# A post-norm attention and FFN layer: rope products one unit later on VectorE, and the last parts of h on ScalarE and GpSimd

## The chip, the cores and the metric

One core of one Trainium2 chip runs the whole program. The metric is the device time of one execution in microseconds; the figure for the kernel before is the median of three runs. A second source is one profiled execution, whose own time is given beside its span.

## What is computed

The input is x of 4 batches, 512 positions and 512 channels.

```python
q, k, v = x @ Wq.T, x @ Wk.T, x @ Wv.T        # 32 query heads, 8 key heads, 16 channels each
q, k = rope(q), rope(k)                       # q*cos + rotate_half(q)*sin
attn = softmax(causal(q @ k.T / 4)) @ v
x1 = layernorm(x + attn @ Wo.T)
W1, W2, W3 = [base + mean(abs(w - base)) * sign(w - base) for w, base in three pairs]
h = silu(x1 @ W1.T) * (x1 @ W3.T)             # 1792 channels
out = layernorm(x1 + h @ W2.T)
```

## The kernel before, in words

**Precision.** Matmuls that need float32 are made of three: each operand is split into a high part (a rounded copy) and a low part (what the copy lost), and `three` (L985 to L987) adds high by high, high by low and low by high. The rotated q and k are split into three bfloat16 parts, `parts[:, 0..2]`, and stacked in `Qs` and `Ks` by DMA.

**Attention** runs in sections, one for each batch and one more to finish the last, and a section has eight stages, one for each key head. A section handles batch `cur`, finishes `prev` and prepares `nxt`. A stage has eleven units, n = 0 to 10, and every engine's program walks through them in order. For each unit TensorE computes scores of the stage's head (`pass1`, L1084), VectorE takes their negated row maxima (`maxima`, L836, from PSUM), TensorE computes the shifted scores of the head two stages back (`pass2`, L1101 and L1103), ScalarE takes their exponentials (`exp_unit`, L618), and TensorE multiplies by V (`pv`, L1111) at units 0, 2, 6 and 9. `pass1` has two PSUM banks: unit n waits on `p1_free` until the maxima of unit n-2 are done. `pass2` waits on `exped` in the same way, three banks deep. `pv` of a head's first key tile (unit 6) waits for `o_out`, ScalarE's copy of the previous head's output (L625, at unit 4).

**The projection** of one 128-row tile of q, k or v is spread over units 3, 5, 7 and 8 of some stages (`project`, L985 to L987 on `wqH`). Stages 1, 2, 4, 5 and 6 project tiles of q or k (`ROPES`), stage 0 one of v; in section 3 only stages 0 to 2 project. That makes 17 rope tiles in the sections, and three more before them. In stages 4 to 7 of sections 1 to 4 the output projection of the previous batch (`project_out`, L985 to L987 on `woH`) runs too: in stages 4 to 6 at units 7, 9 and 10, in stage 7 at units 1 to 3. VectorE adds its result to y (`add_out`, L857) at unit 1 of the stage after, and in stage 7 at unit 4 too. Projections, transposes and output projections take turns in two PSUM banks: each waits on `g_free` until the use before the last is released. The uses of a stage are numbered maxima, projection, turn of V, output; in stage 7 output comes first. So the output projection of stage 7 waits for the rope products of stage 6.

**One rope tile**: VectorE multiplies the tile by cos (`rope_products` with i = 0, L824) after unit 9's maxima, one half by sin (i = 1, L826) after unit 10's, the other half by sin (i = 2, L828) after unit 0's in the next stage, which releases the bank. Product 0 waits for `lo_out` of the tile before. GpSimd adds them (L494), ScalarE makes the high part at its unit 3 (L606), GpSimd the remainder (L498), ScalarE the middle part at its unit 7 (L610), GpSimd the low part (L502). SyncE sends each part by DMA (L358) and in the same order also the transposed maxima (`max_copy`, L844 on VectorE after unit 3's maxima, then the DMA of L406), the output head (L430) and its return (L438, L439). ScalarE's `high` waits until the DMAs of the tile before have left `parts`.

**The FFN** goes through 14 row tiles of W1, W3 and W2 and for each through the four batches: 56 units, two tiles to a pair, TensorE working on `gate_up` of unit n+1 (24 matmuls) and then `down` of unit n (12 matmuls). `silu` on VectorE is four instructions: hb (L719, after ScalarE's sigmoid L571), hf (L722), the high part hH (L724) and the low part hL (L726), whose end releases `down(n)`, on `h_out`. `accumulate` (L733) adds the four results of `down` to y. In the last four units VectorE also takes each batch's statistics (`norm`, L739 to L748), ScalarE takes the square root (L575, another function table than the sigmoid's), GpSimd the shift (L560), ScalarE normalizes the batch (L579); for the last batch VectorE does half (L753). `norm(b)` writes `mean` only after batch b-1 is normalized.

The order within a unit, and which statement stands at which unit, is written out by hand:

```python
if st and n == 0 and sec.use("project", st - 1) and st - 1 in ROPES:      # L903
    rope_products(ROPES[st - 1] + b * N_ROPE, sec.use("project", st - 1), 2)
if st and n == 1 and sec.use("turn", st - 1):                              # L905
    turn_copy(TURN[st - 1], sec.use("turn", st - 1))
```

Of the kernel before, what the change touches and what calls it, by code (L numbers as in the profile page):

```python
# [30 lines left out]
ALU = mybir.AluOpType  # L31
# [127 lines left out]
def layer(nc, xt, x, wqkv, wo, wall, cos, sin, ident, identf, mask, out):  # L159
    with ExitStack() as top:  # L160
        def sem(name):
            return top.enter_context(nc.semaphore(name))
# [58 lines left out]
        gu_done = sem("gu_done")  # L221
        sig_out = sem("sig_out")
        h_out = sem("h_out")
        y_done = sem("y_done")
        y_free = sem("y_free")
        fchain = sem("fchain")
# [23 lines left out]
        def turn_bank(n):  # L250

            return n % 2

        TURN_X1 = (3, 4, 6, 7, 9, 10)
        FIRST_PAIR = (0, 1, 2, B, B - 1, B + 1, B + 2, B + 3)
# [5 lines left out]
        with ExitStack() as ctx:  # L261
# [68 lines left out]
            with nc.Block() as block:  # L330
# [142 lines left out]
                def _(pool):  # L473
                    def weight_diff(it, par):
                        pool.wait_ge(w_in[par], (it + 1) * 48)
                        for t in range(3):
                            w = Wr[par][:, t]
                            pool.tensor_tensor(w[:, 0], w[:, 0], w[:, 1], ALU.subtract).then_inc(w_diff, 1)  # L478
# [76 lines left out]
                    with pool.Fori(1, PAIRS) as it:  # L555
                        weight_diff(it, 0)
                        weight_diff(it, 1)
                    for b in range(B):
                        pool.wait_ge(std2_out, b + 1)
                        pool.tensor_tensor(shift[:], mean[:], rs[:], ALU.mult).then_inc(shift2_out, 1)  # L560

                @block.scalar
                def _(act):
# [18 lines left out]
                    def pair(it, first, last):  # L582
                        for u in range(UNITS):
                            i, b = u // B, u % B
                            if not (last and u == UNITS - 1) and not (first and u == 0):
                                sigmoid(it * UNITS + u + 1, (u + 1) % 2)
                            if first and u in (1, 2):
                                for n in range((B - 1) * KT + 2 * u - 2, (B - 1) * KT + 2 * u):
                                    turned_high(n)
                            if b < 3 and not (last and i == 1) and not (first and i == 0):  # L590
                                sign(it * 6 + 3 * i + 3, (i + 1) % 2, b)
                            if last and i == 1:
                                for done in {0: (), B - 1: (B - 2, B - 1)}.get(b, (b - 1,)):
                                    std(done)
# [103 lines left out]
                def _(dve):  # L698
# [18 lines left out]
                    def silu(n, par):  # L717
                        dve.wait_ge(sig_out, n + 1)
                        a = flink(dve.tensor_tensor(hb[:], PS[:, 2 * par, :], sg[:, par], ALU.mult))  # L719
                        dve.wait_ge(fchain, a)  # L720
                        dve.wait_ge(gu_done, n * 2 + 2)
                        a = flink(dve.tensor_tensor(hf[:], PS[:, 2 * par + 1, :], hb[:], ALU.mult))  # L722
                        dve.wait_ge(fchain, a)
                        a = flink(dve.tensor_copy(hH[:, par], hf[:]))  # L724
                        dve.wait_ge(fchain, a)
                        dve.tensor_tensor(hL[:, par], hf[:], hH[:, par].bitcast(F32), ALU.subtract).then_inc(h_out, 1)  # L726
# [161 lines left out]
                    def section(sec):  # L888
                        b = sec.b
                        full = sec.prev and sec.nxt  # L890
                        if full:
                            links[:] = [b * CH_SECTION + (CH_FIRST - CH_SECTION), 0]
                        elif sec.prev:
                            links[:] = [CH_FIRST + CH_SECTION * (b - 1), 0]
                        for st in range(NKV):
                            g = (b * NKV + st, st) if sec.cur else None
                            t = sec.tile(st, 4)
                            if not sec.cur and st == 0:
                                coefficients()
                            for n in range(NU):  # L900
                                if g:
                                    maxima(g, n)
                                if st and n == 0 and sec.use("project", st - 1) and st - 1 in ROPES:  # L903
                                    rope_products(ROPES[st - 1] + b * N_ROPE, sec.use("project", st - 1), 2)
                                if st and n == 1 and sec.use("turn", st - 1):  # L905
                                    turn_copy(TURN[st - 1], sec.use("turn", st - 1))

                                at = {1: (st - 1, 0), 2: (st - 1, 1)}
                                if st == NKV - 1:
                                    at[4], at[5] = (st, 0), (st, 1)  # L910
                                if n in at and sec.use("out", at[n][0]):
                                    of = at[n][0]
                                    (add_out, statistics)[at[n][1]](b - 1, of - OUT_STEP, sec.use("out", of))
                                    if not sec.cur and n == 2 and of < OUT_STEP + 2:
                                        weights(3, 1, of - OUT_STEP)
                                if n == (4 if st == 7 else 3) and sec.use("max", st):
                                    max_copy(sec.behind(st, 1), sec.use("max", st))
                                if n == 4 and t:
                                    dve.wait_ge(den_in, t[0] * 16 + 16)
                                    dve.wait_ge(o_norm, t[0] + 1)  # L920
                                    dve.reciprocal(inv[:], den[:]).then_inc(den_inv, 1)
                                if not sec.cur and st == 0 and n == TURN_X1[0]:
                                    means()
                                if not sec.cur and st < 2 and n in TURN_X1:
                                    turned_low(6 * st + TURN_X1.index(n))
                                if not sec.cur and st == 1 and n in (5, 8):
                                    weights(0, 0, n // 3 - 1)
                                if not sec.prev and st == 1 and n in (2, 4, 6, 8):
                                    k = n // 2 - 1
                                    if k == 0:  # L930
                                        dve.wait_ge(wo_in, 16)
                                    a = link(dve.tensor_copy(woH[:, k], raw_o[:, k]))
                                    dve.wait_ge(chain, a)
                                    dve.tensor_tensor(woL[:, k], raw_o[:, k], woH[:, k].bitcast(F32), ALU.subtract
                                                      ).then_inc(wsplit, 1)
                                if sec.nxt and (st, n) in SPLIT_X:
                                    for k in SPLIT_X[st, n]:
                                        high_x(b + 1, k)
                                use = sec.use("project", st)
                                if n in (9, 10) and use and st in ROPES:  # L940
                                    rope_products(ROPES[st] + b * N_ROPE, use, n - 9)
                                if n == 9 and use and st not in ROPES:
                                    dve.wait_ge(g_done, use[0] + 1)
                                    dve.tensor_copy(vT[:], g_bank(use[1])).then_inc(g_free, 1)
                            if not sec.cur and st == 1:
                                weights(0, 0, 2)
                            if not sec.cur and st == 3:
                                begin_ffn()
                            if st == NKV - 1 and sec.prev:
                                dve.wait_ge(std_out, b)  # L950
                                for t in (2, 3):
                                    yt = y[:, (b - 1) * QT + t, :]
                                    dve.tensor_scalar(yt, yt, mv[:, t, 0:1], rs[:, t:t + 1], ALU.subtract,
                                                      ALU.mult).then_inc(x1_out, 1)
                        assert not full or links[1] == CH_SECTION
# [291 lines left out]
```

## Time and profile before

| | |
|---|---|
| median of 3 runs | 980.52 us (980.4 to 981.2) |
| the profiled execution: time, span | 985.8 us, 984.0 us |
| TensorE matmul busy | 896.1 us (91%) |
| VectorE busy | 717.0 us (73%) |
| ScalarE, GpSimd busy | 359.4 us (37%), 259.1 us (26%) |
| mean granted TensorE clock | 0.967 of full speed |
| first unit of attention to start of the FFN | about 34 to 497 us |

Busy shares are averages over stages with different limits; TensorE's matmuls are pipelined, so that it counts as busy where it is not at its peak. A time in a row is counted from the start of the span, and all rows below come from that one execution.

### The profile page before, as it was taken

Reading aid. Unit: us, or ns where it says so; the run is one execution under the profiler, and the core shown is the slowest. Engines: PE = TensorE matmul, PEld = TensorE weight load, DVE = VectorE, ACT = ScalarE, POOL = GpSimd, SP = SyncE. Lnnn points to the kernel's source line nnn. Section 1 sums busy time; section 2 is a strip of 40 time slices with the busy share of each in tenths; the row PEclk is TensorE's granted clock in tenths of the full one; section 3 lists DMA queues with packets and bytes.
Section 4 is the critical chain, followed back from the end, with each engine's and each line's share of the span. In section 5 each row is a group of like instructions: output and inputs, shape, how many; then the busy total and the mean of one; then the engine's idle time right before and its main releaser. Section 6 shows DMA issues by size and latency. Waiting matters only on the chain.

```text
span 984.0 us, 15539 instructions
## 1 busy us (share of the span) xinstructions
PE 896.1 (91%) x5186; PEld 608.6 (62%) x5186; DVE 717.0 (73%) x1888; ACT 359.4 (37%) x689; POOL 259.1 (26%) x323
## 2 busy tenths in 40 slices
PE   4488998899998999899898999999999999999993
PEld 3244444455443545444477888888888888888882
DVE  7687775757776766766558878777877787777777
ACT  3136655654765556654932111111111111111134
POOL 2136525744366442411331110111001100110000
PEclk9679998999999999999999999999999999999997
DMA  7937785854667532520340111011101110110004
GB/s 204 165 91 199 220 224 160 179 139 117 144 176 187 140 91 67 112 59 26 130 162 7 58 65 65 1 64 64 64 0 64 64 64 0 64 64 0 1 17 155
DMA packets 49692, 95.28 MB, mean 97 GB/s; under 512 B 11424, under 2 KB 25760, under 8 KB 48608
## 3 DMA queue, kind: packets, MB, share of 16 engines
q1 hardware_dynamic: 49632, 94.53, 34.7%
q8 instruction: 32, 0.52, 0.2%
q14 instruction: 28, 0.23, 0.1%
HBM read 66.72 MB, written 14.02 MB: 82 GB/s over the span
## 4 chain that ended last, share of the span: by engine, by line
PE 71%; DVE 12%; DMA 7%; issue 5%; SPq 2%; ACT 2%; POOL 1%; ACTq 0%; DVEq 0%; POOLq 0%
PE PS L985 18%; PE PS L987 17%; PE PS L986 17%; PE PS L1084 6%; PE PS L1111 5%; DVE masked L836 5%; PE PS L1101 4%; PE PS L1103 2%; DMA o_dram<-Oe 1%; DMA xraw<-xt 1%; SPq L358 1%; DMA Qs<-parts 1%; DVE rp L828 1%; DMA Qs<-masked 1%; DVE y L733 1%
## 5 line engine op out<-in xcount | busy, mean ns | idle before, releaser
L836 DVE CUSTOM_DVE_ANT_0 masked<-PS,mkw 128x384 bf16<-128x384 f32 (+3 forms) x512 | 230.6, 485 | 114.8 <-PE PS L1084 111.7
L618 ACT ACTIVATE Pt<-PS 128x512 f32<-128x512 f32 (+1 forms) x352 | 190.8, 562 | 162.4 <-PE PS L1103 140.6
L1084 PE MATMUL PS<-Ks,Qs 96*128 96x384 bf16 (+3 forms) x512 | 135.5, 317 | 47.0 <-DVE negM L836 32.1
L985 PE MATMUL PS<-XH,WH 128*128 128x512 f32 x448 | 174.5, 390 | 3.0 <-DVE XL L791 3.0
L986 PE MATMUL PS<-XL,WH 128*128 128x512 f32 x448 | 174.3, 389 | 0.0
L987 PE MATMUL PS<-XH,WL 128*128 128x512 f32 x448 | 174.3, 389 | 0.0
L571 ACT ACTIVATE sg<-PS 128x512 f32<-128x512 f32 x56 | 33.6, 600 | 373.7 <-PE PS L987 373.7
L1101 PE MATMUL PS<-Qs,Ks 99*128 99x256 bf16 (+3 forms) x512 | 141.3, 309 | 3.1 <-ACT Pt L618 1.8
L733 DVE TENSOR_TENSOR y<-PS,y 128x512 f32<-128x512 f32 x224 | 138.7, 682 | 0.0
L478 POOL TENSOR_TENSOR Wr<-Wr 128x512 f32<-128x512 f32 x42 | 54.1, 1316 | 308.0 <-DMA Wr<-wall 308.0
L1084 PEld LDWEIGHTS PS<-Ks,Qs 96*128 96x128 bf16 x512 | 41.8, 100 | 149.5 <-DVE negM L836 100.7
L1111 PE MATMUL PS<-Pt,V 128*32 128x512 f32 (+3 forms) x1024 | 97.0, 452 | 6.3 <-ACT Oe L625 3.8
L1103 PE MATMUL PS<-idb,mkw 128*128 128x128 bf16 x512 | 101.0, 223 | 0.0
L985 PEld LDWEIGHTS PS<-XH,WH 128*128 128x128 f32 x448 | 84.1, 188 | 21.0 <-DVE XL L791 3.7
L987 PEld LDWEIGHTS PS<-XH,WL 128*128 128x128 f32 x448 | 84.1, 188 | 17.5
L986 PEld LDWEIGHTS PS<-XL,WH 128*128 128x128 f32 x448 | 84.1, 188 | 17.5
L985 PE MATMUL PS<-WH,hH 128*128 128x512 f32 x224 | 87.4, 390 | 0.9 <-DVE y L733 0.9
L722 DVE TENSOR_TENSOR hf<-PS,hb 128x512 f32<-128x512 f32 x56 | 38.7, 692 | 67.8 <-PE PS L987 67.6
L987 PE MATMUL PS<-WH,hL 128*128 128x512 f32 x224 | 87.2, 389 | 0.0
L986 PE MATMUL PS<-WL,hH 128*128 128x512 f32 x224 | 87.1, 389 | 0.0
L511 POOL TENSOR_TENSOR co<-co 128x512 f32<-128x512 f32 x42 | 54.0, 1287 | 63.9 <-DMA co<-wall 63.9
L1103 PEld LDWEIGHTS PS<-idb,mkw 128*128 128x128 bf16 x512 | 51.4, 100 | 24.7 <-issue 3.0
(108 smaller groups left out, 1233.3 us busy)
## 6 DMA issues: line engine op xcount, KB each, us to landing
co<-wall SPq DMA_DIRECT2D x42, 512.0 KB, 5.7
Wr<-wall SPq DMA_DIRECT2D x42, 512.0 KB, 4.7
Qs<-parts SPq DMA_DIRECT2D x90, 128.0 KB, 4.0
o_dram<-Oe SPq DMA_DIRECT2D x32, 256.0 KB, 3.4
Oc<-o_dram SPq DMA_DIRECT2D x16, 256.0 KB
y<-x SPq DMA_DIRECT2D x4, 1024.0 KB, 8.6
Inv<-inv_dram SPq DMA_DIRECT2D x16, 256.0 KB
xraw<-xt SPq DMA_DIRECT2D x14, 256.0 KB, 4.4
```

Source lines behind the costliest of these rows:

```text
L478: pool.tensor_tensor(w[:, 0], w[:, 0], w[:, 1], ALU.subtract).then_inc(w_diff, 1)
L511: pool.tensor_tensor(co[:, c % 2, 0], co[:, c % 2, 0], co[:, c % 2, 1], ALU.subtract).then_inc(co_diff, 1)
L618: act.activation(Pt[:, t % 2, h:h + m, P * t:S], PS[:, BANKS_P2[(g[0] * NU + n) % 3], 0:m * w].rearrange("p (m w) -> p m w", m=m), ACT.Exp ...
L733: dve.tensor_tensor(yt, PS[:, BANK_Y + t, :], yt, ALU.add).then_inc(y_free, 1)
L836: least = dve.tensor_tensor_reduce(masked[:, (g[0] * NU + n) % 2, i * w:(i + 1) * w], bank, mkw[:, S - w:S], -1.0, -MASKED, ALU.add, ALU.m ...
L985: pe.matmul(dst, stH, moH, start=(k == 0), stop=False)
L986: pe.matmul(dst, stH, moL, start=False, stop=False)
L987: return pe.matmul(dst, stL, moH, start=False, stop=(k == n - 1))
L1084: last = pe.matmul(bank[:, i * w:(i + 1) * w], Qs[0:ROWS, GH * g[1] + h0 + i, P * t:P * (t + 1)], Ks[0:ROWS, g[1], 0:w], start=True, stop= ...
L1101: pe.matmul(bank[:, i * w:(i + 1) * w], Ks[0:ROWS + 3, g[1], P * t:P * (t + 1)], Qs[0:ROWS + 3, GH * g[1] + h0 + i, P * t:S], start=True, ...
L1103: last = pe.matmul(bank[:, i * w:i * w + P], mk, idb[:], start=False, stop=True)
L1111: last = pe.matmul(PS[32 * h:32 * (h + 1), BANK_O, P * t:S], V[:, t, g[1], :], Pt[:, t % 2, h, P * t:S], start=(t == 0), stop=(t == QT - 1 ...
```

## The change

It does two things. In the stages' loop on VectorE the products i = 0, 1, 2 of each of the 17 rope tiles come after the maxima of unit 10, of unit 0 and of unit 1 of the next stage, where they came after those of units 9, 10 and 0. The three tiles before the sections stay as they are. And for FFN units 53, 54 and 55 (`SHARED`, the last weight tile with batches 1 to 3) `silu` ends with hf; ScalarE then makes hH right after that unit's sigmoid and GpSimd makes hL, and `h_out` is raised by GpSimd. GpSimd's third one stands between the shifts of batch 0 and batch 1.

```diff
+        SHARED = tuple(range(PAIRS * UNITS - B + 1, PAIRS * UNITS))
@@ gpsimd
+                    def low_h(i):
+                        par = SHARED[i] % 2
+                        pool.wait_ge(h_high, i + 1)
+                        pool.tensor_tensor(hL[:, par], hf[:], hH[:, par].bitcast(F32), ALU.subtract).then_inc(h_out, 1)
+
+                    low_h(0)
+                    low_h(1)
                     for b in range(B):
                         pool.wait_ge(std2_out, b + 1)
                         pool.tensor_tensor(shift[:], mean[:], rs[:], ALU.mult).then_inc(shift2_out, 1)
+                        if b == 0:
+                            low_h(2)
@@ scalar, pair
                                 sigmoid(it * UNITS + u + 1, (u + 1) % 2)
+                            if last and it * UNITS + u + 1 in SHARED:
+                                act.wait_ge(hf_out, SHARED.index(it * UNITS + u + 1) + 1)
+                                act.activation(hH[:, (u + 1) % 2], hf[:], ACT.Copy).then_inc(h_high, 1)
@@ vector, silu
+                        if isinstance(n, int) and n in SHARED:
+                            dve.wait_ge(h_out, n + 2)
+                            dve.tensor_tensor(hf[:], PS[:, 2 * par + 1, :], hb[:], ALU.mult).then_inc(hf_out, 1)
+                            return
@@ vector, section
-                                if st and n == 0 and sec.use("project", st - 1) and st - 1 in ROPES:
-                                    rope_products(ROPES[st - 1] + b * N_ROPE, sec.use("project", st - 1), 2)
+                                if st and n in (0, 1) and sec.use("project", st - 1) and st - 1 in ROPES:
+                                    rope_products(ROPES[st - 1] + b * N_ROPE, sec.use("project", st - 1), n + 1)
...
-                                if n in (9, 10) and use and st in ROPES:
-                                    rope_products(ROPES[st] + b * N_ROPE, use, n - 9)
+                                if n == 10 and use and st in ROPES:
+                                    rope_products(ROPES[st] + b * N_ROPE, use, 0)
```

## Rows read from the trace of the kernel before

**Rows 1.** Busy time by stretch: PE, PEld, DVE, ACT, POOL, then granted clock, DMA share, GB/s.

```profile
307.00:311.00 4.00, 3.45 (x20) 1.67 (x21) 3.44 (x20) 1.46 (x3) 3.34 (x6) 0.69 0.98 179
...
497.00:946.00 449.00, 446.53 (x1977) 369.30 (x1977) 340.26 (x561) 59.95 (x103) 53.15 (x42) 1.00 0.13 47
```

**Rows 2.** Who waited for whom, 30 to 440 us: total, times, longest.

```profile
PE PS L1084 <- DVE negM L836: 30.0, 50, 1.5
```

**Rows 3.** Timeline of VectorE, section 2, stage 1, after units 9 and 10: start, duration.

```profile
277.31 0.69 DVE L824 TENSOR_TENSOR rp<-PS,cs 128x512 f32<-128x512 f32 x1
278.53 0.69 DVE L836 CUSTOM_DVE_ANT_0 masked<-PS,mkw 128x512 bf16<-128x512 f32 x1 [0.53 <-PE PS L1084]
```

**Rows 4.** Timeline of VectorE: what a product takes of its stream.

```profile
57.51 0.69 DVE L824 TENSOR_TENSOR rp<-PS,cs 128x512 f32<-128x512 f32 x1
58.11 0.68 DVE L836 CUSTOM_DVE_ANT_0 masked<-PS,mkw 128x512 bf16<-128x512 f32 x1
...
242.00 0.08 DVE L836 DVE_READ_ACCUMULATOR2_ANT negM<- 128x1 f32 x1
242.11 0.69 DVE L828 TENSOR_TENSOR rp<-PS,sn 64x512 f32<-64x512 f32 x1
242.83 0.42 DVE L836 CUSTOM_DVE_ANT_0 masked<-PS,mkw 128x256 bf16<-128x256 f32 x1
```

**Rows 5.** Timelines of VectorE and TensorE, section 1, stage 6, units 1 to 5.

```profile
227.74 0.69 DVE L857 TENSOR_TENSOR y<-PS,y 128x512 f32<-128x512 f32 x1
...
228.48 0.50 PE L985 MATMUL PS<-xH,wqH 128*128 128x512 f32 x1
...
230.44 0.34 PE L1084 MATMUL PS<-Ks,Qs 96*128 96x384 bf16 x1 [0.53 <-DVE negM L836]
```

**Rows 6.** Timelines of TensorE and VectorE, section 1, stage 7, unit 1.

```profile
242.85 0.50 PE L985 MATMUL PS<-woH,OH 128*128 128x512 f32 x1 [0.29 <-DVE rp L828]
...
243.53 0.69 DVE L857 TENSOR_TENSOR y<-PS,y 128x512 f32<-128x512 f32 x1
```

**Rows 7.** Timelines of VectorE and TensorE, section 2, stage 2, units 1 to 3.

```profile
282.34 0.42 DVE L848 COPY V<-PS 128x256 f32<-128x256 f32 x1
...
282.90 0.47 PE L985 MATMUL PS<-xH,wqH 128*128 128x512 f32 x1
```

**Rows 8.** The chain that ended last (SPq), and timelines of ScalarE and TensorE, stages 2 and 3.

```profile
284.19 0.80 SPq L406
...
298.19 0.63 ACT L606 ACTIVATE parts<-rp 128x512 bf16<-128x512 f32 x1 [1.14 <-DMA Qs<-parts]
...
299.74 0.64 PE L1111 MATMUL PS<-Pt,V 128*32 128x512 f32 x4 [1.61 <-ACT Oe L625]
```

**Rows 9.** Timeline of VectorE, FFN units 52, 53 and 55.

```profile
938.02 0.69 DVE L722 TENSOR_TENSOR hf<-PS,hb 128x512 f32<-128x512 f32 x1 [1.44 <-PE PS L987]
...
946.18 0.69 DVE L722 TENSOR_TENSOR hf<-PS,hb 128x512 f32<-128x512 f32 x1 [1.47 <-PE PS L987]
...
962.64 0.66 DVE L719 TENSOR_TENSOR hb<-PS,sg 128x512 f32<-128x512 f32 x1
...
964.07 0.43 DVE L724 CAST hH<-hf 128x512 fp32r<-128x512 f32 x1
...
965.14 2.48 DVE L733 TENSOR_TENSOR y<-PS,y 128x512 f32<-128x512 f32 x4
```

**Rows 10.** Timeline of ScalarE: a table switch; normalizing batch 0; sigmoid of unit 55.

```profile
253.20 1.28 ACT L618 ACT_TABLE_LOAD   x1
254.50 1.58 ACT L618 ACTIVATE Pt<-PS 128x512 f32<-128x512 f32 x3
...
954.71 2.94 ACT L579 ACTIVATE y<-y,few 128x512 f32<-128x512 f32 x4 [0.32 <-POOL few L560]
...
959.71 0.60 ACT L571 ACTIVATE sg<-PS 128x512 f32<-128x512 f32 x1 [0.77 <-PE PS L987]
```

**Rows 11.** One line of the kernel: GpSimd's subtraction of a high part; min, median, max ns.

```profile
L544 POOL TENSOR_TENSOR OL<-Oc,OH x16: 1259/1277/1354, 151.9 to 509.3; 128x512 fp32r<-128x512 f32 x16
```

More of the change, by code:

```diff
@@ L223, in layer @@
         h_out = sem("h_out")
+        hf_out = sem("hf_out")
+        h_high = sem("h_high")
         y_done = sem("y_done")
```

## The prediction

> **What bounds the kernel now.** I read the page's span and busy shares first, then busy time by stretch. In the FFN TensorE is busy for 446.53 of 449 us at full clock [rows 1]; there a change on VectorE is worth nothing until the last units. In attention the waits show TensorE and VectorE in a tight exchange: TensorE's scores (`pass1`) waited 50 times for maxima, 30.0 us in all [rows 2]. So where VectorE does its extra work matters there. The timelines of the single stages then say which part of a stage has room. Ahead of unit 10's maxima VectorE still idles 0.53 us after product 0 [rows 3]: that product costs nothing where it stands. From unit 0 to unit 5 of a stage it is more often TensorE that waits for VectorE; the stages below are taken one kind at a time.
>
> **The price of a product.** Product 0 takes 0.60 us of VectorE's stream (57.51 to 58.11), and a product of half the rows 0.83 us (242.00 to 242.83) [rows 4], of which 0.11 is the start after the maxima's last readout. The number of instructions does not change. What changes is that the free slot between units 9 and 10 is given up and one of 0.83 us is opened between units 1 and 2. In between, product 0 stands where product 1 was (up to 0.2 us shorter) and product 1 where product 2 was (the same). In stages where units 0 and 1 were late because of VectorE, they come up to 0.2 us earlier; everything from unit 2 on comes 0.6 to 0.83 us later.
>
> **Stages 5 and 6 of sections 1 and 2 (four times).** At unit 1 VectorE goes from the last readout to `add_out` at 227.74, and TensorE's projection starts at 228.48 as soon as that has released its bank (227.74 + 0.69 + 0.05). Product 2 put ahead of it makes it 0.83 us later. The maxima of units 2 and 3 move with it, and TensorE's unit 5, which waited 0.53 us for them, too [rows 5]. The waits don't add, they are one shift: **0.83 x 4 = 3.3 us**. Below, it is bounded by nothing (if TensorE were late for another cause), above by 0.83 each.
>
> **Stage 7 of sections 1 and 2 (twice).** The output projection at unit 1 waits for the bank that product 2 of stage 6 releases: it started at 242.85 after an idle 0.29 us [rows 6]. In the changed order the maxima of unit 1 come first, which ended in a readout at 243.53 (there `add_out` starts), and product 2 ends at 243.53 + 0.11 + 0.69 = 244.33. TensorE starts at 244.38, 1.53 us later, and its four parts of the projection at units 1 to 3 are all behind it: **1.5 x 2 = 3.1 us**. This is the largest single shift, and the one that is queued on TensorE itself: `pass1` and `pass2` of the next units stand behind the waiting matmul.
>
> **Stages 2 and 3 of sections 1 to 3 (three pairs).** The copy of V at 282.34 releases the bank of the projection at 282.90 [rows 7]. It comes 0.83 - 0.2 = 0.6 us later. The copy of the transposed maxima, behind unit 3, comes as much later, and with it the DMA of SyncE's line 406 at 284.19, behind which stand the DMAs of the rope parts of this tile, the head's output and its return. At their end ScalarE waits in stage 3 for `parts` to be free (1.14 us, until 298.19), and TensorE waits 1.61 us for the copy that is behind it on ScalarE [rows 8]. So in stage 3 TensorE has 1.6 us of room for a delay of its own, and what counts is the chain's 0.6: **0.6 x 3 = 1.9 us**. Bounds: 0.2 each if the DMAs absorb most of it, 1.4 each if in the other runs this DMA wait isn't there and both stages pay their own.
>
> **Section 0 (five tiles)** has no output projection, so no such bank wait; VectorE is the later one in part of the stages, as in rows 7. I have 0.6 us for stages 2 and 3 together and little for the others, and what DMA waits follow can swallow some. Bounds 0 and 5 x 0.83 = 4.2; I take **1.0 us**, nearer to the first, since most of these stages have a larger room at units 4 to 6.
>
> The rest of the rope chain moves 1.3 to 1.5 us later (a set of maxima plus a product). GpSimd's addition, the remainder and the low part, ScalarE's high part at unit 3, and SyncE's DMAs of the parts follow. On ScalarE the high part had some 0.7 us of room, so exponentials behind it come about 0.7 late, no more than TensorE itself by then. I cost this at nothing; if the cover is gone it is 0.7 us for a stage. Its upper bound is in the range.
>
> **The tail.** From unit 53's hf on, VectorE has no pause: hH and hL of a unit take 1.07 us (964.07 to 965.14 [rows 9]). Taking them off three units frees 3.2 us, but not 3.2 us of time. TensorE brings unit 54 at its pace: hf went from 938.02 to 946.18, 8.16 us a unit, so hf of unit 54 can't start before 954.34 [rows 9]. ScalarE copies it at 955.1 (0.63 us by the like copy in [rows 8]), and only then loads the square root's table. The added wait holds the whole normalizing of batch 0 behind it: load 1.28, root and GpSimd's shift some 0.5, four tiles 2.94, load of the sigmoid's table 1.28 [rows 10]: 955.74 + 1.28 + 0.53 + 2.94 + 1.28 = 961.8, where the sigmoid of unit 55 had started at 959.71. It ends at 962.4, so hb of unit 55 starts at 962.47, against 962.64 before [rows 9]. Nearly all that was won until then is lost to this wait. What stays is this 0.17, hH and hL of the last unit, 1.07, and one start of about 0.1: **1.3 us less**. GpSimd's low part takes 1.28 us [rows 11]: hf 963.86, copy 964.6, low part 965.9. `down(55)` started at 965.97 before and starts at about 966.05; its last result comes before VectorE asks for it, after the third batch's statistics. Bounds: a gain of 2.5 us if the sigmoid isn't held up, a loss of 1 us.
>
> The switch of tables is 1.28 us with 0.02 to the next instruction (253.20 to 254.50 [rows 10]). The Trainium skill (ScalarE: Activation LUTs, "What ACT_TABLE_LOAD costs") gives the load the same 1.28 us, but adds a drain of about 1.38 to every switch. The trace shows no such drain. By the page the chain above, with its two switches, would be an estimated 2.8 us longer.
>
> **Sum.** 3.3 + 3.1 + 1.9 + 1.0 - 1.3 = 8.0 us more. The profiled execution takes 985.8 us, 5.3 above the median; with the change I expect about 993.8 in a profile and 980.5 + 8.0 = **988.5 us** as a median. A measurement of this kernel tells about 0.2% (2 us) from no change.
>
> **Rivals.**
> - *More than the shifts.* After pauses of TensorE its clock falls: behind the 1.61 us wait [rows 8] it was granted 0.69 of full speed over 4 us, most of them at 1.2 GHz instead of 2.4, which loses 1.2 us [rows 1]. Three more such stretches and pairs of stages that pay twice give 988.5 + 3.7 = 992. Against it: the waits get longer by less than 1.6 us each. 16%.
> - *Dear switches.* Each of the two table switches ahead of the sigmoid of unit 55, which copying unit 54's h now holds up, costs 1.3 to 1.4 us more than in rows 10, and all of VectorE's last part waits for it: 991.3. Rows 10 speak against it. 1%. This is what the Trainium skill's drain (ScalarE: Activation LUTs, "What ACT_TABLE_LOAD costs") would do here.
> - *Half of it.* DMA waits and room that I didn't follow take up part: stages 7 and half of the rest, 984.5. For it: in stage 3 I saw such room. 12%.
> - *No change.* TensorE's waits only change place, and the tail gives 1.3: within 2 us of 980.5. Against it: in rows 5 and 6 it already waits, and nothing behind stands idle. 4%. That the edit doesn't act can be excluded: 53 to 55 are units of the last pair, where n is a plain number.
> - *Faster.* Product 0 holds back unit 10's maxima (it may have to wait for `lo_out` there), and moving it lets them start up to 0.60 us earlier. If that happens in at least half of the 17 stages and carries through to unit 2, it outweighs the product there. With 0.2 each and the tail, 980.5 - 3.4 - 1.3 = 975.8. It decides where VectorE has no idle time ahead of unit 10; rows 3 show 0.53 us of idle time instead. 7%.
> - The forecast itself, 986 to 991: 60%.
>
> The range, 984 to 993, leaves out the last two and the edges. Slower 0.89, same 0.04, faster 0.07.
>
> **What would show it.** Stage 7's first output projection waits about 1.8 us for L828 instead of 0.29. Maxima of unit 2 start 0.6 to 0.8 us later in their stages, and TensorE's waits for maxima at units 4 and 5 grow; in all, waits of L1084 and L985 for VectorE grow by 5 to 8 us. VectorE's idle time ahead of unit 10 grows by about 0.6 in each rope stage. In the tail hb of unit 55 waits about 1.1 us for the sigmoid, and 1.3 us are won from there. Wrong would be: L985 in stage 7 not later, or stages 5 and 6 of equal length.

## The result: slower by about 10 us, and the profile after

| | before | after |
|---|---|---|
| median of 10 runs on the same chip | 977.83 us (976.17 to 982.92) | 989.79 us (984.85 to 992.27) |
| ratio, 95% interval | | 1.0102 [1.0077, 1.0126] |
| profiled execution: time, span | 985.8, 984.0 us | 988.79, 986.6 us |

The ratio is worth 10.0 us, with an interval of 7.5 to 12.3 us; the two medians lie 12.0 us apart. The experiments below are compared by their ratios. All ten runs of the changed kernel lie within the range forecast, 984 to 993. But the profiled executions differ by 2.6 us of span alone. The one of before was slower than all ten of its timed runs: in section 1, which has output projections and loads side by side, its stages 1 and 4 took 17.9 and 18.3 us where those of the changed kernel took 13.3 and 14.6. So the two spans can't be subtracted, and the 993.8 us that the forecast gave for a profile, 985.8 + 8.0, was built on that slow execution. I compared stage by stage; a stage runs from its first score matmul to that of the next stage.

The page of the changed kernel, its first lines:

```profile
span 986.6 us, 15539 instructions
...
PE 897.4 (91%) x5186; PEld 607.4 (62%) x5186; DVE 713.2 (72%) x1882; ACT 361.7 (37%) x692; POOL 263.5 (27%) x326
```

VectorE is 3.8 us less busy (717.0 before), mostly the six instructions that it no longer has, and the kernel is slower. The busy shares say nothing of this change.

The waits of TensorE from 30 to 444 us, changed kernel: total, times, longest. L1104 and L1005 are the scores and the first matmul of a projection (L1084 and L985 before), L848 is product 2, L868 the copy of V, L877 `add_out`.

```profile
PE PS L1104 <- DVE negM L856: 27.3, 44, 1.6
...
PE PS L1005 <- DVE rp L848: 3.6, 2, 1.8
PE PS L1005 <- DVE y L877: 3.3, 4, 0.8
...
PE PS L1005 <- DVE V L868: 2.2, 4, 0.6
```

Before, the same view had 30.0 us in 50 waits for maxima [rows 2] and, of the other three, only this:

```profile
PE PS L985 <- DVE rp L828: 0.6, 2, 0.3
```

TensorE's waits for a bank of a projection went from 0.6 to 9.1 us. They are two, four and four waits: two stages 7, four stages 5 and 6, four stages 2.

Next the same places as in the rows of before. VectorE and TensorE of the changed kernel, section 1, stage 6, units 1 to 5 [rows 5]:

```profile
225.58 0.68 DVE L848 TENSOR_TENSOR rp<-PS,sn 64x512 f32<-64x512 f32 x1
226.30 0.69 DVE L877 TENSOR_TENSOR y<-PS,y 128x512 f32<-128x512 f32 x1
...
227.04 0.50 PE L1005 MATMUL PS<-xH,wqH 128*128 128x512 f32 x1 [0.82 <-DVE y L877]
...
229.00 0.34 PE L1104 MATMUL PS<-Ks,Qs 96*128 96x384 bf16 x1 [0.53 <-DVE negM L856]
```

Product 2 stands ahead of `add_out`, and the projection behind it waits 0.82 us. The wait for maxima at unit 5 is still 0.53 us, as it was: the delay shows once, where it starts. Section 1, stage 7 [rows 6]:

```profile
242.19 0.69 DVE L848 TENSOR_TENSOR rp<-PS,sn 64x512 f32<-64x512 f32 x1
...
242.93 0.50 PE L1005 MATMUL PS<-woH,OH 128*128 128x512 f32 x1 [1.81 <-DVE rp L848]
```

The output projection waits 1.81 us where it waited 0.29. Section 2, stages 1 and 2 [rows 3, 7]:

```profile
278.61 0.69 DVE L856 CUSTOM_DVE_ANT_0 masked<-PS,mkw 128x512 bf16<-128x512 f32 x1 [1.13 <-PE PS L1104]
...
283.01 0.42 DVE L868 COPY V<-PS 128x256 f32<-128x256 f32 x1
283.49 0.50 PE L1005 MATMUL PS<-xH,wqH 128*128 128x512 f32 x1 [0.56 <-DVE V L868]
```

Ahead of unit 10 VectorE idles 1.13 us instead of 0.53: the slot that product 0 left is not used by anyone. In stage 2 the copy of V comes 0.6 us later than before, counted from the stage's start (278.87 here, 278.80 before), as forecast.

The three stages by stretch: start and end, length, busy time of PE, PEld, DVE, ACT and POOL, granted clock, DMA share, GB/s. First stage 6 and 7 of section 1 and stage 7 of section 2 of the kernel before:

```profile
224.93:240.71 15.78, 14.99 (x106) 8.08 (x105) 10.66 (x39) 8.70 (x18) 8.12 (x11) 1.00 0.40 124
240.71:254.30 13.59, 12.24 (x95) 6.10 (x94) 10.77 (x43) 8.16 (x14) 3.96 (x5) 1.00 0.33 68
354.18:367.76 13.58, 12.23 (x94) 6.08 (x94) 10.76 (x43) 8.16 (x14) 3.96 (x5) 1.00 0.34 67
```

and of the changed kernel:

```profile
222.66:239.27 16.61, 15.01 (x106) 8.08 (x106) 10.75 (x39) 8.81 (x18) 8.12 (x11) 1.00 0.38 117
239.27:254.37 15.10, 12.24 (x94) 6.09 (x94) 11.64 (x44) 8.16 (x14) 3.96 (x5) 1.00 0.31 62
356.64:373.24 16.60, 13.74 (x95) 6.69 (x95) 11.64 (x44) 8.16 (x14) 3.96 (x5) 0.90 0.29 55
```

Stage 6 is 0.83 us longer. Stage 7 of section 1 is 1.51 us longer at full clock. Stage 7 of section 2 is 3.02 us longer, and there the granted clock is 0.90: part of the stretch was at 1.2 GHz, so that TensorE is busy for 1.5 us more with the same matmuls. That is the part that the forecast's sum does not have.

The tail of the changed kernel, VectorE [rows 9] and ScalarE [rows 10] (L740 is hf, L735 hb, L768 the reciprocal of a batch's statistics, L602 the new high part, L588 the root, L592 normalizing, L584 the sigmoid). VectorE starts with hf of unit 53 and ends with the last reciprocal:

```profile
950.24 0.69 DVE L740 TENSOR_TENSOR hf<-PS,hb 128x512 f32<-128x512 f32 x1 [1.45 <-PE PS L1007]
...
958.40 0.69 DVE L740 TENSOR_TENSOR hf<-PS,hb 128x512 f32<-128x512 f32 x1 [0.54 <-DVE hb L735]
...
966.47 0.69 DVE L735 TENSOR_TENSOR hb<-PS,sg 128x512 f32<-128x512 f32 x1 [1.02 <-ACT sg L584]
...
979.85 0.18 DVE L768 RECIPROCAL few<-few 128x4 f32<-128x4 f32 x1
```

```profile
959.12 0.63 ACT L602 ACTIVATE hH<-hf 128x512 fp32r<-128x512 f32 x1 [2.90 <-DVE hf L740]
959.77 1.28 ACT L588 ACT_TABLE_LOAD   x1
961.07 0.20 ACT L588 ACTIVATE few<-few 128x4 f32<-128x4 f32 x1
961.59 2.94 ACT L592 ACTIVATE y<-y,few 128x512 f32<-128x512 f32 x4 [0.31 <-POOL few L571]
964.54 1.28 ACT L584 ACT_TABLE_LOAD   x1
965.83 0.60 ACT L584 ACTIVATE sg<-PS 128x512 f32<-128x512 f32 x1
```

The last reciprocal of the kernel before:

```profile
977.20 0.18 DVE L748 RECIPROCAL few<-few 128x4 f32<-128x4 f32 x1
```

The copy of unit 54's h stands ahead of the root's table, and VectorE waits 1.02 us for the sigmoid of unit 55 behind it. The last reciprocal comes 979.85 - 950.24 = 29.61 us after the start of unit 53's hf; before it was 977.20 - 946.18 = 31.02 [rows 9]. So the tail gains 1.4 us. Both table loads start within 0.02 us of the end of the instruction ahead of them, and the next instruction starts within 0.02 us behind them; the drain of 1.38 us that the Trainium skill (ScalarE: Activation LUTs, "What ACT_TABLE_LOAD costs") adds to a switch isn't seen here either.

### The profile page after: what moved, and what is told of

Same layout as the page of the kernel before. It is cut to its first block, busy times and chain, and to the rows that moved or that the text cites. A ratio compares the mean times of both kernels' runs of the same rounds, so it can differ in the third digit from the quotient of the medians.

```text
span 986.6 us, 15539 instructions
## 1 busy us (share of the span) xinstructions
PE 897.4 (91%) x5186; PEld 607.4 (62%) x5186; DVE 713.2 (72%) x1882; ACT 361.7 (37%) x692; POOL 263.5 (27%) x326
## 4 chain that ended last, share of the span: by engine, by line
PE 70%; DVE 13%; DMA 5%; issue 5%; ACT 3%; SPq 2%; POOL 1%; ACTq 0%; POOLq 0%; DVEq 0%
PE PS L1005 18%; PE PS L1006 17%; PE PS L1007 17%; PE PS L1131 6%; PE PS L1104 6%; DVE masked L856 5%; PE PS L1121 4%; PE PS L1123 2%; DVE rp L846 1%; DVE rp L848 1%; DMA Qs<-parts 1%; SPq L362 1%; DMA o_dram<-Oe 1%; ACT Pt L634 1%; DMA xraw<-xt 1%
## 5 line engine op out<-in xcount | busy, mean ns | idle before, releaser
L1005 PE MATMUL PS<-XH,WH 128*128 128x512 f32 x448 | 174.6, 390 | 2.2 <-DVE XL L811 2.2
L1104 PE MATMUL PS<-Ks,Qs 96*128 96x384 bf16 (+3 forms) x512 | 134.8, 316 | 44.7 <-DVE negM L856 29.4
L584 ACT ACTIVATE sg<-PS 128x512 f32<-128x512 f32 x56 | 33.6, 600 | 368.6 <-PE PS L1007 368.6
L482 POOL TENSOR_TENSOR Wr<-Wr 128x512 f32<-128x512 f32 x42 | 54.1, 1314 | 308.5 <-DMA Wr<-wall 308.5
L1104 PEld LDWEIGHTS PS<-Ks,Qs 96*128 96x128 bf16 x512 | 41.6, 99 | 149.0 <-DVE negM L856 98.5
L1131 PE MATMUL PS<-Pt,V 128*32 128x512 f32 (+3 forms) x1024 | 99.3, 461 | 4.4 <-ACT Oe L641 3.0
L1005 PEld LDWEIGHTS PS<-XH,WH 128*128 128x128 f32 x448 | 84.1, 188 | 20.5 <-DVE XL L811 2.9
L1005 PE MATMUL PS<-WH,hH 128*128 128x512 f32 x224 | 87.5, 391 | 0.8 <-POOL hL L565 0.8
L742 DVE TENSOR_TENSOR hf<-PS,hb 128x512 f32<-128x512 f32 x53 | 36.6, 691 | 65.6 <-PE PS L1007 65.5
L1123 PEld LDWEIGHTS PS<-idb,mkw 128*128 128x128 bf16 x512 | 51.4, 100 | 24.3 <-issue 2.8
```

The source lines that it names most:

```text
L1005: pe.matmul(dst, stH, moH, start=(k == 0), stop=False)
L1104: last = pe.matmul(bank[:, i * w:(i + 1) * w], Qs[0:ROWS, GH * g[1] + h0 + i, P * t:P * (t + 1)], Ks[0:ROWS, g[1], 0:w], start=True, stop= ...
L1123: last = pe.matmul(bank[:, i * w:i * w + P], mk, idb[:], start=False, stop=True)
L1131: last = pe.matmul(PS[32 * h:32 * (h + 1), BANK_O, P * t:S], V[:, t, g[1], :], Pt[:, t % 2, h, P * t:S], start=(t == 0), stop=(t == QT - 1 ...
```

## The experiments

All ratios are against runs of the kernel before on the same chip, with a 95% interval. The three questions: what is each part of the change worth, is TensorE's clock what made stage 7 dearer than its shift, and does the mechanism work in the other direction?

**e1: the rope products alone.** The three edits to the tail are left out.

> Only the rope products are moved; the last units of h stay on VectorE. Theory of the shifts: 9.3 us slower than before (3.3 in stages 5 and 6, 3.1 in stage 7, 1.9 in stages 2 and 3, 1.0 in section 0), so a ratio near 1.0095, slower than the whole change by 1.3 us. In the profile stages 5 and 6 of sections 1 and 2 are 16.6 us long instead of 15.8, and the tail is as before. Rival, that much of the loss is the new code at the end: then this is clearly less than 1.010 and the tail alone is slower than before. Rival, the clock: the loss goes with a lower mean granted clock and the stages at full clock have kept their length.

990.69 us, ratio 1.0122 [1.0085, 1.016], 11.9 us where 9.3 was expected. The rope part is the whole loss. Stages 5 and 6 take 16.60 or 16.61 us, four times of four.

**e2: the tail alone.** The rope products are as before.

> Only the last three units of h are shared out; the rope products stand where they stood. Theory: 1.3 us faster than before (ratio 0.9987), with hf of unit 53 to VectorE's last reciprocal 29.6 us instead of 31.0, and a wait of some 1 us of hb of unit 55 for the sigmoid. Rival, that the three removed pairs of instructions are worth their full 3.2 us: ratio 0.9967 and 27.8 us.

975.5 us, ratio 0.9989 [0.9967, 1.001]. The interval can't tell it from no change; the trace can: the tail takes 29.61 us from hf of unit 53 to the last reciprocal, as in the changed kernel, and the stages are those of before. It is a gain of 1.4 us.

**e3: only the tile of stage 6 later**, so only stage 7 (and its like in section 0) gets the late products.

```diff
-if st and n == 0 and sec.use("project", st - 1) and st - 1 in ROPES:
-    rope_products(..., 2)
+if st and n in (0, 1) and sec.use("project", st - 1) and st - 1 in ROPES and (st == 7 or n == 0):
+    rope_products(..., n + 1 if st == 7 else 2)
...
-if n in (9, 10) and use and st in ROPES:
-    rope_products(..., n - 9)
+if n in (9, 10) and use and st in ROPES and (st < 6 or n == 10):
+    rope_products(..., 0 if st == 6 else n - 9)
```

> Only the tile of stage 6 has its products later (its last product stands in stage 7), in sections 0 to 2. Theory of the bank: 1.5 us in stage 7 of sections 1 and 2 each, TensorE's first output projection of stage 7 waits 1.8 us for the last product, 3.1 to 3.9 us in all (ratio 1.0035). Rival, that it is only the later maxima that cost (0.83 a stage, and in stage 7 they have room): 0 to 1 us, since VectorE idles there at unit 4.

983.55 us, ratio 1.0065 [1.0041, 1.0088], 6.3 us: about twice what the two shifts of 1.5 us give, and more than was expected. Stage 7 of section 1 and of section 2 by stretch:

```profile
236.93:255.06 18.13, 15.28 (x95) 7.64 (x94) 11.64 (x44) 8.15 (x14) 3.96 (x5) 0.81 0.25 51
353.24:368.34 15.10, 12.24 (x94) 6.09 (x94) 11.64 (x44) 8.16 (x14) 3.97 (x5) 1.00 0.32 61
```

and TensorE in the first of them, behind the pause:

```profile
240.58 0.79 PE L985 MATMUL PS<-woH,OH 128*128 128x512 f32 x1 [1.81 <-DVE rp L828]
```

The pause is the same 1.81 us as in the changed kernel, but here the first matmul behind it takes 0.79 us instead of 0.50, and the stage is 4.5 us longer than before: 1.5 of shift and 3.0 of a lower clock. Over the three kernels with this pause (changed, e1, e3) there are six such stages: 15.10, 16.60, 18.06, 16.60, 18.13 and 15.10 us. The clock fell in four of them; the mean of the six is 16.60, which is 3.0 us over the 13.58 of before. Twice that is 6.0 us, close to the 6.3 measured. In the other kernels, which don't have this pause, the clock stayed at 1.00 in all twenty stages 7 of sections 1 and 2.

**e4: products 1 and 2 both behind unit 0**, product 0 behind unit 10. The tile is finished as early as in the kernel before, but product 1 stands in the stage's start.

```diff
 if st and n == 0 and sec.use("project", st - 1) and st - 1 in ROPES:
-    rope_products(..., 2)
+    for i in (1, 2):
+        rope_products(..., i)
...
-if n in (9, 10) and use and st in ROPES:
-    rope_products(..., n - 9)
+if n == 10 and use and st in ROPES:
+    rope_products(..., 0)
```

> Product 0 after unit 10 as in the change, products 1 and 2 both after unit 0, so the bank is released before unit 1's maxima. Rope only, tail as before. Theory: stages 5 and 6 lose the same 0.83 us (the slot is now ahead of unit 1's maxima), stage 7 loses 0.8 instead of 1.5, so 1.4 to 2 us less than with the rope change alone: ratio near 1.008. Rival, that the loss is the moved release of the bank alone, not the maxima: then nearly all of the loss of stages 5 and 6 goes too and the ratio is 1.003 or less.

985.93 us, ratio 1.0077 [1.0038, 1.0116]. Stages 5 and 6 take 16.48 us and stage 7 takes 14.28 (15.78 and 13.58 before). TensorE in stage 7 of section 1:

```profile
242.27 0.50 PE L986 MATMUL PS<-woH,OH 128*128 128x512 f32 x1 [1.00 <-DVE rp L828]
```

With a pause of 1.00 us the clock stays at 1.00 in both stages 7. Of the loss of 0.83 us in stages 5 and 6, 0.70 stays: it comes mostly from the product in the first units, wherever in them it stands, and not from the moved release of the bank. Against e1 the ratio is 4.4 us lower, where 1.4 to 2 was expected, but the two intervals overlap. In the profiles the two stages 7 take 28.6 us together against 34.7 in e1, and 4.5 us of that difference is the clock.

**e5: the changed kernel, with the output projection of stage 7 one unit later**, so that the same products meet a matmul that asks later.

```diff
-for k in ({1: (0,), 2: (1,), 3: (2, 3)} if st == 7 else ...
+for k in ({2: (0,), 3: (1, 2, 3)} if st == 7 else ...
```

> The whole change, but TensorE's first part of the output projection in stage 7 stands at unit 2 instead of unit 1 (parts 1 to 3 at unit 3), so TensorE does unit 2's scores while product 2 is still to come. Theory (the wait of 1.8 us at that matmul costs 1.5 us and makes the clock fall behind it, which costs 1.5 to 4.5 us in about half of the cases): the wait is under 1 us, stage 7 of sections 1 and 2 is near 14.2 us long instead of 15.1 to 18.1, the clock does not fall in it, and the kernel is 2 to 6 us faster than the whole change (ratio to before 1.004 to 1.008). Rival, that the long stage 7 comes from the later maxima or from a clock that falls anyway: stage 7 keeps 15.1 us or more.

986.6 us, ratio 1.0074 [1.0051, 1.0097]. The waits of TensorE for product 2:

```profile
PE PS L1005 <- DVE rp L848: 1.9, 2, 1.0
```

and stage 7 of section 1 by stretch, 14.00 us at full clock (section 2: 14.01):

```profile
239.89:253.89 14.00, 12.00 (x94) 6.20 (x94) 11.42 (x44) 8.05 (x14) 3.98 (x5) 1.00 0.34 66
```

The two stages 7 take 28.0 us together, where the changed kernel took 31.7. The ratio is 2.7 us below that of the changed kernel, but the intervals overlap, so the whole times alone don't show the gain.

**e9: e3 with that same edit**, which leaves the place of the output projection as the only difference to e3.

> As the run with only stage 6's tile later, but TensorE's first part of the output projection in stage 7 stands at unit 2. Theory (of the 6 us that tile cost, 3 are the wait itself and 3 the clock that falls behind a pause of 1.8 us): the pause is 0.9 to 1.0 us, the clock stays up in stage 7, stage 7 is 14.0 us long in sections 1 and 2, and the whole costs about 0.9 us against before: ratio 1.000 to 1.002. Rival, that stage 6's tile costs through its later parts and DMAs (a later chain in the next section), not through this matmul: the ratio stays near 1.006.

979.98 us, ratio 1.0017 [0.9998, 1.0035]; e3 had 1.0065. Stages 7 take 14.01 us, twice, at a granted clock of 1.00. From 6.3 us to 1.7 with VectorE's order untouched, and these two intervals don't overlap. So the cost is mostly TensorE's pause and what the clock does behind it, not VectorE's work in stage 7. What the later output projection is worth by itself, with the products in their old places, was not run.

**e10 and e11: the other tiles by kind.** In e10 only the tiles of stages 4 and 5 in sections with an output projection come later, in e11 only those of stages 1 and 2 in all four sections.

```diff
-if n in (9, 10) and use and st in ROPES:
-    rope_products(..., n - 9)
+if n in (9, 10) and use and st in ROPES and (not (sec.prev and st in (4, 5)) or n == 10):
+    rope_products(..., 0 if sec.prev and st in (4, 5) else n - 9)
```

(and the same at units 0 and 1; in e11 the condition is `st in (1, 2)`).

> Only the tiles of stages 4 and 5 of sections 1 and 2 have their products later (four tiles, which end in stages 5 and 6). Theory: 0.83 us each, 3.3 us in all, ratio 1.0034, stages 5 and 6 at 16.6 us, stage 7 at 13.6 us and all of them at full clock. Rival, that the pauses of 0.82 us also bring the clock down: 5 us and more.

980.89 us, ratio 1.003 [1.0009, 1.0051], 2.9 us. The four stages are 16.6 us, stage 7 stays at 13.59.

> Only the tiles of stages 1 and 2 have their products later, in all four sections. Theory: 0.6 us for a section (stage 2 is 0.57 us longer, and in stage 3 the wait for ScalarE takes the rest), 2.3 us in all, ratio 1.0023. Rival, that stages 2 and 3 each pay, since their wait for the DMA of the parts is moved as well: 1.2 us or more for a section, ratio 1.005.

983.89 us, ratio 1.0044 [1.0022, 1.0067], 4.3 us, where my own theory had 1.0023 and its rival 1.005. Section 2 stages 2 and 3, and section 3 stages 2 and 3:

```profile
279.56:292.78 13.22, 12.07 (x96) 5.97 (x94) 9.72 (x38) 8.65 (x18) 8.16 (x10) 1.00 0.70 171
292.78:307.58 14.80, 12.42 (x89) 5.39 (x86) 10.75 (x41) 8.94 (x19) 9.50 (x11) 0.77 0.83 197
392.68:407.45 14.77, 13.62 (x96) 6.84 (x94) 9.98 (x38) 7.58 (x14) 5.65 (x8) 0.88 0.43 92
407.45:420.64 13.19, 11.22 (x89) 4.74 (x86) 9.34 (x38) 7.66 (x15) 5.33 (x8) 0.87 0.47 95
```

and the two of section 3 in the changed kernel, by the same view:

```profile
397.73:410.96 13.23, 12.09 (x97) 5.99 (x95) 9.72 (x38) 7.48 (x14) 5.68 (x8) 1.00 0.47 101
410.96:423.18 12.22, 9.81 (x88) 4.42 (x86) 9.22 (x38) 7.65 (x15) 5.22 (x8) 1.00 0.50 103
```

Before, these two took 12.65 and 12.01 us. At full clock the moved products cost 0.6 us in stage 2 and at most 0.2 in stage 3 of this section: the chain's price, as forecast, so here the rival that stage 3 pays as much again isn't borne out. In section 0 it is: stage 3 took 12.48 us at full clock in e11, 0.7 more than the 11.76 of before. But where the clock is at 0.88 and 0.87, as in e11, the same two stages of section 3 take 2.1 and 1.2 us more than before, and the excess is again in TensorE's busy time (13.62 against 12.09, 11.22 against 9.81). In section 2 stage 3 the low clock is there in kernels with the old order too (14.47 us in e2, 14.48 in e10, both at 0.76), so that it is no cost of the change there. In section 3 stage 3 it fell in three of the four kernels with these tiles moved as in the change (13.2 to 13.5 us at 0.87 in e1, e5 and e11), and in one of the eight with the old order (e6, 13.46 at 0.87). Stage 2 of sections 1 to 3 took 12.65 or 12.66 us at full clock in all 24 cases of the old order; in the twelve of the new order it took 13.2 us in ten and 14.8 us, at 0.88, in two. I read the excess of e11 over 2.3 us as stage 3 of section 0 and the clock; the clock's part rests on the profiled executions, since no run takes these pauses away.

**e6: the mechanism turned round.** In stages 4, 5 and 6 of sections with an output projection product 2 comes right behind product 1, after unit 10, and not in the next stage's start.

```diff
-if st and n == 0 and sec.use("project", st - 1) and st - 1 in ROPES:
+if st and n == 0 and sec.use("project", st - 1) and st - 1 in ROPES and not (sec.prev and st > 4):
     rope_products(..., 2)
...
 if n in (9, 10) and use and st in ROPES:
     rope_products(..., n - 9)
+    if n == 10 and sec.prev and st > 3:
+        rope_products(..., 2)
```

> The kernel before, with product 2 right behind product 1 after unit 10 in stages 4, 5 and 6 of the sections with an output projection (the opposite direction of the change, in the places where VectorE idles 0.7 us ahead of unit 0). Theory: the slot ahead of unit 1's maxima is closed, stages 5 and 6 take 15.1 us instead of 15.8, stage 7 loses its 0.29 us wait, 3 to 3.5 us faster than before in all (ratio 0.9965). Rival, that 15.8 us is TensorE's own length and the products only fill VectorE's time: no difference (1.000).

975.79 us, ratio 0.9973 [0.9947, 0.9998]. Section 1, stages 5 and 7:

```profile
201.62:216.89 15.27, 14.72 (x107) 8.07 (x106) 10.87 (x41) 8.70 (x18) 6.90 (x10) 1.00 0.61 129
...
232.16:245.24 13.08, 12.03 (x94) 6.10 (x94) 10.49 (x43) 8.16 (x14) 3.96 (x5) 1.00 0.34 71
```

0.51 us less in each of four stages and 0.50 in two, 3.0 in all; the ratio is 2.6 us. It isn't the 0.83 of a product: TensorE still waits 0.53 us at unit 5, and at the early units it becomes the later one itself.

```profile
221.89 0.34 PE L1086 MATMUL PS<-Ks,Qs 96*128 96x384 bf16 x1 [0.53 <-DVE negM L836]
```

**e7: the tail with the root first.** ScalarE normalizes batch 0 before it copies unit 54's h, and GpSimd makes the low part of that unit after the shift of batch 0. The rope products are as before; the edit is shown against the tail of the changed kernel.

```diff
@@ scalar, pair
-if last and it * UNITS + u + 1 in SHARED:
+if last and it * UNITS + u + 1 in SHARED and b != 1:
     high_h(it * UNITS + u + 1)
...
     std(done)
+if last and i == 1 and b == 1:
+    high_h(it * UNITS + u + 1)
@@ gpsimd
 low_h(0)
-low_h(1)
 ...
 if b == 0:
+    low_h(1)
     low_h(2)
```

> The tail alone, but ScalarE normalizes batch 0 before it copies h of unit 54, and GpSimd's batch 0 shift stands ahead of its second low part. Theory (the copy held up the square root's table, the four tiles, and with them the sigmoid of unit 55): hb of unit 55 no longer waits for the sigmoid, and from hf of unit 53 to the last reciprocal it is 29.2 us, 1.7 to 1.8 us less than before and 0.4 less than with the tail of the change; ratio 0.998. Rival, that h of unit 54 now comes too late for TensorE: a wait at its first matmul of that unit, and nothing won against before.

975.78 us, ratio 0.999 [0.9966, 1.0014]: again too little for whole runs to tell, so I go by the trace. ScalarE, behind the table load of batch 0's root:

```profile
944.40 2.94 ACT L592 ACTIVATE y<-y,few 128x512 f32<-128x512 f32 x4 [0.31 <-POOL few L570]
947.24 0.62 ACT L597 ACTIVATE hH<-hf 128x512 fp32r<-128x512 f32 x1
...
950.13 0.60 ACT L584 ACTIVATE sg<-PS 128x512 f32<-128x512 f32 x1 [0.97 <-PE PS L1012]
```

Now ScalarE waits for TensorE with the sigmoid, not VectorE for ScalarE, and hb of unit 55 starts without a wait. TensorE's first matmul on unit 54's h starts without a wait too, so the rival isn't borne out. The tail is 29.25 us, 1.8 less than before and 0.4 less than in the changed kernel.

**e8: e6 and e7 together.**

> The products early as in the run before last and the tail as in the last run, together. Theory: the two parts are 470 us apart and add, 5 us faster than before, ratio 0.995. Rival, that one of them is worth nothing: 0.9965 to 0.998.

973.78 us, ratio 0.9955 [0.993, 0.9979], 4.4 us faster than the kernel before, and so faster than both kernels. The traces of the parts give 3.0 + 1.8 = 4.8.

## Why the prediction was right, and where it was off

- *Stages 5 and 6*: 0.83 us each was forecast, and it measured 15.78 to 16.61, four times of four. e10, which has these alone, costs 2.9 us [0.9, 5.0] against 3.3.
- *Stage 7, the shift*: a pause of "about 1.8 us" was forecast and 1.81 came; the stage is 1.5 us longer where the clock stays full. **This is the term that was mis-sized: 3.1 us forecast, 6.0 us in the mean of six stages.** The lower clock stood only among the rivals, with the argument that "the waits get longer by less than 1.6 us each". That argument has two faults. It compares the growth of the wait with a pause, while TensorE idles for the whole 1.81 us. And it puts the fall of the clock behind the wrong pause. In the trace of before, the clock stayed full for 8.8 us after the wait of 1.61 us had ended (299.74 [rows 8]). It fell at 308.5, behind waits for maxima of 1.37 and 0.51 us that ended at 307.04 and 308.22:

```profile
295.50:308.50 13.00, 9.14 (x76) 4.21 (x77) 8.85 (x37) 8.39 (x19) 8.53 (x12) 1.00 0.95 211
308.00:309.00 1.00, 0.78 (x4) 0.32 (x4) 1.00 (x7) 0.34 (x1) 0.99 (x2) 0.74 0.94 164
```

  So the trace of before could not settle what one pause of 1.8 us would do, and the lower clock belonged in the sum with a share. e9 against e3 is the proof by experiment: the same products, a pause of about 1 us, and 4.7 us less.
- *Stages 2 and 3*: 1.9 us, with 0.6 of section 0 beside it, was forecast; e11 costs 4.3 us [2.1, 6.6]. The shifts of sections 1 to 3 were right at full clock: 0.57 in stage 2 and 0.1 to 0.2 in stage 3 (12.01 to 12.23 us in section 3, 12.99 to 13.11 in section 2), which is no more than stage 3 differs between kernels of the old order (11.82 to 12.16 in section 3). The room in stage 3 was used as forecast: in section 2 TensorE's wait of 1.61 us for ScalarE's copy became 1.12. What the sum leaves out is again the clock, in some executions: stage 2 of section 1 took 14.78 us at 0.88 in the changed kernel, and stage 3 of section 3 took 13.32 at 0.87 in e1.
- *Section 0*: 1.0 us was forecast for five tiles, and stages 3 to 6 alone come out above it. Stage 3, before and changed:

```profile
72.63:84.39 11.76, 9.82 (x89) 4.42 (x86) 8.88 (x37) 8.21 (x18) 8.99 (x11) 1.00 0.74 160
71.02:84.55 13.53, 11.25 (x88) 4.57 (x86) 10.16 (x39) 8.31 (x18) 9.02 (x11) 0.87 0.73 174
```

  It took 11.75 to 11.77 us at full clock in seven of the eight kernels with the old order in it (12.42 at 0.86 in e8), 12.48 at full clock in e11, and 13.3 to 13.6 at 0.87 in the changed kernel, e1, e4 and e5: 0.7 us of products and about 1 us of clock. The room that the forecast counted on is not there: in this stage TensorE waited only 0.37 us for ScalarE's copy before, against 1.61 in section 2. Stages 5 and 6 took 12.78 us against 12.66. Stages 3 to 6 together took 51.4 to 51.6 us in the changed kernel, e1 and e5, and 49.9 to 50.1 in those seven: 1.5 us. Stages 0 to 2 and 7 scatter by 1.5 to 3 us between executions, so that what they add isn't known.
- *The slot ahead of unit 10*: VectorE's idle time there grew from 0.53 to 1.13, by the forecast 0.6.
- *The tail*: 1.3 forecast, 1.4 measured; 1.1 us of waiting for the sigmoid forecast, 1.02 measured; what is lost there is found again by e7's order.
- *The waits*: TensorE's for VectorE were to grow by 5 to 8 us. L1005's grew by 8.5 and L1104's fell by 2.7, which is 5.8 together. That the sum fell into the range is partly luck: that the waits for maxima would grow was wrong, and the one at unit 5 is still 0.53. The shift is waited for once, at the projection, and everything behind it is late by as much without a wait.
- *The sum*: +8.0 forecast, +10.0 [7.5, 12.3] measured by the ratio and +12.0 between the medians. That the median, 989.79 us, lies only 1.3 us above the 988.5 forecast is partly luck: the forecast started from 980.52, the median of three runs, and the median of all ten is 977.83. The excess is mostly of the kind that the rival "More than the shifts" describes, which had 992, or 11.5 us more. The parts measured alone are 6.3 + 2.9 + 4.3 = 13.5 us for the rope edits, and e1 has 11.9 [8.3, 15.6]; less the tail's 1.4 that is 10.5 to 12.1. Which of the stages get the lower clock differs between executions, and the parts can't be told finer than their intervals of about 2 us each way.
- *Still open*: no run has section 0 alone, and no run keeps the pauses of stages 2 and 3 away, so the clock's part there rests on one profiled execution of each kernel.

## What to carry to other kernels

Where two engines exchange work by turns, ask of a moved instruction what stands directly behind it at the new place: here product 0 cost nothing where VectorE was idle, and product 2 cost its full 0.83 us where TensorE's next bank was released behind it. When a wait of TensorE is lengthened, take its new total, not its growth, and hold it against the pauses of like length in the trace, those behind which the clock fell and those behind which it did not; if both are there, as here, put the clock into the sum with a share and not at nothing. Compare two traces by stages of the same work; where a part is worth less than the scatter of whole runs, as the tail here, a stretch between two fixed instructions still measures it to a tenth of a microsecond.

## What the runs showed that I had not expected

The clock is not the same for the same pause: behind 1.81 us it fell in four of six stages, and the stage took 15.1, 16.6 or 18.1 us. In sixteen stages 5 and 6, which have a pause of 0.82 us and one of 0.53 behind it, and behind pauses of 0.96 to 1.00 us (stage 7 of e4, e5 and e9, six stages) it stayed at 1.00 every time. Yet in stages 2 and 3, where pauses of 0.5 to 0.9 us follow one another, the same order of work ran at 1.00 in some kernels and at 0.87 or 0.88 in others. TensorE in section 3, stages 2 and 3 of e11, at the low clock:

```profile
396.12 0.34 PE L1084 MATMUL PS<-Ks,Qs 96*128 96x384 bf16 x1 [0.49 <-DVE negM L836]
397.29 0.72 PE L985 MATMUL PS<-xH,wqH 128*128 128x512 f32 x1 [0.56 <-DVE V L848]
...
412.42 0.34 PE L1084 MATMUL PS<-Ks,Qs 96*128 96x384 bf16 x1 [0.86 <-DVE negM L836]
```

and of the changed kernel, at full clock:

```profile
402.35 0.50 PE L1005 MATMUL PS<-xH,wqH 128*128 128x512 f32 x1 [0.56 <-DVE V L868]
...
415.93 0.34 PE L1104 MATMUL PS<-Ks,Qs 96*128 96x384 bf16 x1 [0.85 <-DVE negM L856]
```

The pauses are the same to 0.01 us; the first matmul of the projection takes 0.72 us in the one and 0.50 in the other. What decides between the outcomes, the runs don't show.
